# First distances in halves, second quarter of distances ahead of its sums, last marks and last shared output reordered

**Trace summary.** One profiled execution on the slowest core, in us unless ns is written; L12 is line 12 of the kernel. 1 busy time (PEld: TensorE's weight loads), 2 busy tenths in 40 slices (PEclk: granted clock), 3 DMA queues, 4 the chain that ended last, 5 costly groups with the idle time before them and its releaser, 6 DMA issues. The chain is left out here.

```text
span 724.9 us, 11108 instructions
## 1 busy us (share of the span) xinstructions
PE 592.5 (82%) x3567; PEld 474.0 (65%) x3567; DVE 609.4 (84%) x2445; ACT 359.4 (50%) x580; POOL 115.4 (16%) x114
## 2 busy tenths in 40 slices
PE   5588887637757208788999999999999999999994
PEld 3364433312222104377688789999999999999994
DVE  7579999999999889897897827888888888888872
ACT  5653554513214106776411016666666666666651
POOL 3000000000000000100000021333333333333311
PEclk9978999978879757989999999999999999999997
DMA  8232424033100035010710026666666666666311
GB/s 285 54 64 59 58 44 74 0 73 44 22 7 0 0 145 241 2 60 0 260 52 31 30 72 229 219 223 220 225 221 222 222 222 222 224 222 220 87 16 21
DMA packets 65992, 85.06 MB, mean 117 GB/s; under 512 B 42670, under 2 KB 55086, under 8 KB 59406
## 3 DMA queue, kind: packets, MB, share of 16 engines
q1 hardware_dynamic: 59790, 75.70, 32.6%
q0 software_dynamic: 6144, 8.65, 6.1%
HBM read 70.63 MB, written 13.71 MB: 116 GB/s over the span
## 5 line engine op out<-in xcount | busy, mean ns | idle before, releaser
L1579 PE MATMUL gps<-xgT,wt 128*128 128x256 f32 x768 | 113.0, 283 | 1.7 <-PEq L1193 1.7
L1579 PE MATMUL ups<-xgT,wt 128*128 128x256 f32 x768 | 113.0, 283 | 0.0
L1579 PEld LDWEIGHTS gps<-xgT,wt 128*128 128x128 f32 x768 | 101.2, 192 | 2.0 <-issue 2.0
L1579 PEld LDWEIGHTS ups<-xgT,wt 128*128 128x128 f32 x768 | 101.3, 192 | 0.0
L1633 ACT ACTIVATE silE<-gps,bT 128x256 f32<-128x256 f32 x128 | 60.7, 474 | 76.8 <-PE gps L1579 76.2
L1586 PE MATMUL ops<-wt,hidE 128*128 128x256 f32 x768 | 98.2, 284 | 0.0
L1586 PEld LDWEIGHTS ops<-wt,hidE 128*128 128x128 f32 x768 | 93.9, 190 | 0.1
L1673 DVE SCALAR_TENSOR_TENSOR hidden_full<-ups,bT,silE 128x256 f32<-128x256 f32 x128 | 61.6, 481 | 31.4 <-PE ups L1579 22.1
L1554 POOL DMA_INDIRECT out_x<-sout,ids x32 | 55.7, 1741 | 177.6 <-DVE sout L1693 172.8
L474 DVE TENSOR_TENSOR_SCAN rows<-upper,entry_ring,dist 128x33 f32<-128x33 f32 x286 | 79.5, 278 | 5.1 <-DMA dist<-distances 1.8
L1184 POOL DMA_INDIRECT xg<-token_rows,ids x32 | 47.3, 1480 | 130.4 <-DVE ids L1404 112.3
(11 more groups left out here) (308 smaller groups left out, 1065.2 us busy)
## 6 DMA issues: line engine op xcount, KB each, us to landing
wn<-w_experts SPq DMA_DIRECT2D x27, 1024.0 KB, 7.0
raw<-w_experts SPq DMA_DIRECT2D x21, 1024.0 KB, 7.8
distances<-root SPq DMA_DIRECT2D x32, 128.0 KB, 2.4
dist<-distances SPq DMA_DIRECT2D x16, 256.0 KB, 4.6
X<-x SPq DMA_DIRECT2D x4, 512.0 KB, 6.6
C<-in_C SPq DMA_DIRECT2D x1, 2048.0 KB, 13.7
token_rows<-wn SPq DMA_DIRECT2D x1, 2048.0 KB, 7.8
out_x<-sout SPq DMA_DIRECT2D x8, 256.0 KB, 2.1
```

The lines of the kernel that those rows point to most:

```text
L1579: last = nc.tensor.matmul(ps[n % turn][:, :], wt[k][:, w, at:at + P], xgT[k][:, x, kc * CAP:(kc + 1) * CAP], start=(kc == 0 and i == 0), s ...
```

**Old kernel.**

| | us |
|---|---|
| median of 3 runs | 729.03 |
| lowest and highest | 727.11, 729.37 |
| the profiled execution: its time | 726.67 |
| the profiled execution: its span | 724.9 |
| VectorE busy | 609.4 |
| TensorE busy, matmuls | 592.5 |
| ScalarE busy | 359.4 |

**Task.**

```python
D = sqrt(maximum(aa + bb - 2.0 * (a @ b.T), 0))        # per batch: 512 x 512
r = d_ij + minimum(minimum(up, left), diag)            # scanned over rows and columns
i_idx, j_idx, valid = _backtrack(R, T_small, T_large)
expanded = zeros.at[j_idx].add(small[i_idx] * valid)
x = x + tanh(g_xattn[0]) * expanded                    # small = ctx_1024, large = layernorm(x)
...
scores = sigmoid(h @ gate_w.T); topk_score, topk_ids = top_k(scores.T, 256)
eo = silu(xin @ gw + gb) * (xin @ up_w + up_b); eo = eo @ down_w + down_b
out = zeros.at[topk_ids].add(eo * topk_score)
shared = (silu(x @ sh_gate_w.T) * (x @ sh_up_w.T)) @ sh_down_w.T
x = x + tanh(g_ffn[0]) * (out + shared)
```

**Patch.**

1. The first quarter is handled in halves of 256 columns from ScalarE on. The order (half, batch) is given by `ORDER`; SyncE stores and loads in an order of its own, so that the loads for the first piece wait for first halves only. The last store moves behind the stage's end.
2. `number()`, eleven small VectorE operations, moves from the head of the second stage to the first, ahead of `roots(0, 0)`, and its iotas with it.
3. In the second stage TensorE multiplies batch 0 of the second quarter before the sums of squares, and ScalarE puts the squares of quarters 2 and 3 between the inverses of the second quarter.
4. At the last but one piece `lean` stands before the comparison of the last piece.
5. The last output of the shared expert and its store move from `route` to the head of `run_experts`; its PSUM bank stays allocated, and the experts use half of it as `ops1`.

```diff
-def squared_distances(nc, h, q, b, bank, done):
+def squared_distances(nc, h, q, b, bank, done, begin=0, end=S):
...
-        src = bank[here, :]
-        nc.scalar.activation(h["d2"][here, b, :], src[:, ::-1] if side else src, ACT.Relu, bias=h["aa"][here, q * B + b:q * B + b + 1]).then_inc(done, 1)
+        src = bank[here, S - end:S - begin][:, ::-1] if side else bank[here, begin:end]
+        nc.scalar.activation(h["d2"][here, b, begin:end], src, ACT.Relu, bias=h["aa"][here, q * B + b:q * B + b + 1]).then_inc(done, 1)
...
+        HALVES = ((0, S // 2), (S // 2, S))
+        ORDER = ((0, 0), (0, 1), (1, 0), (0, 2), (1, 1), (0, 3), (1, 2), (1, 3))
...
-            for b in range(B):
-                sp.wait_ge(newton, 3 * (b + 1))
-                store_distances(sp, h, 0, b, h["stored"][b])
-                if b < B - 1:
-                    sp.wait_ge(h["stored"][b], 16 * SIDES)
-                    load_distances(sp, h, 0, PIECE, slice(b * SIDES * NK, (b + 1) * SIDES * NK), h["dist_in"][0])
+
+            def store(half, b):
+                sp.wait_ge(newton, 3 * (ORDER.index((half, b)) + 1))
+                store_distances(sp, h, 0, b, h["stored"][b], *HALVES[half])
+
+            def load(b):
+                sp.wait_ge(h["stored"][b], 16 * SIDES)
+                load_distances(sp, h, 0, PIECE, slice(b * SIDES * NK, (b + 1) * SIDES * NK), h["dist_in"][0])
+
+            store(0, 0)
+            store(0, 1)
+            load(0)
+            store(1, 0)
+            store(0, 2)
+            load(1)
+            store(0, 3)
+            load(2)
+            store(1, 1)
+            load(3)
+            store(1, 2)
...
-            inverses(0)
             turned(2)
+            inverses(0, 0)
             sums(2)
-            inverses(1)
+            inverses(0, 1)
             turned(3)
             sums(3)
-            inverses(2)
-            inverses(3)
+            for half, b in ORDER[2:]:
+                inverses(half, b)
...
-            roots(0)
+            number()
+            roots(0, 0)
             turned(3)
-            roots(1)
-            roots(2)
-            roots(3)
+            for half, b in ORDER[1:]:
+                roots(half, b)
...
         @block.sync
         def _(sp):
-            sp.wait_ge(h["stored"][B - 1], 16 * SIDES)
-            load_distances(sp, h, 0, PIECE, slice((B - 1) * SIDES * NK, P), dist_in[0])
+            store_distances(sp, h, 0, B - 1, h["stored"][B - 1], S // 2, S)
+            for b in range(B):
+                sp.wait_ge(h["stored"][b], 2 * 16 * SIDES)
...
             pe.wait_ge(counted, 1)
+            pe.wait_ge(h["ct_rest"], 16)
+            distances(1, 0)
             for q in range(1, Q):
...
                 if q == 1:
-                    for b in range(B):
+                    for b in range(1, B):
                         distances(1, b)
...
                     left_at(q - 1)
+                lean(q)
                 if q == PIECES - 2:
                     compare(q + 1)
-                lean(q)
...
+            squares(1)
             sums(1)
             for b in range(B):
                 inverses(1, b)
+                if b < Q - 2:
+                    squares(b + 2)
...
-            for n in range(2 * B):
+            for n in range(2 * B - 1):
                 sp.wait_ge(so_ready, n + 1)
...
-            take(LAST)
...
             make(LAST)
+            pe.wait_ge(dn_done, 2 * B)
...
-        ops = [ctx.enter_context(nc.psum_tensor(f"ops{i}", [P, D], F32)) for i in range(2)]
+        ops = [ctx.enter_context(nc.psum_tensor("ops0", [P, D], F32)), h["last_down"][:, 0:D]]
...
+            sp.wait_ge(last_ready, 1)
+            sp.dma_start(out.rearrange("(t p) d -> p t d", p=P)[:, NT - 2:NT, :], h["sout"][:, 1, :].rearrange("p (t d) -> p t d", t=2)).then_inc(h["so_out"][1], 16)
...
+            dve.wait_ge(h["so_out"][1], 16 * (B - 1))
+            nc.vector.scalar_tensor_tensor(out=h["sout"][:, 1, :], in0=h["last_down"][:, :], scalar=h["tg"][:, 1:2],
+                                           in1=h["X"][:, NT - 2:NT, :].rearrange("p t d -> p (t d)"), op0=ALU.mult, op1=ALU.add).then_inc(last_ready, 1)
```

More of the change, by code:

```diff
@@ L94, in distance_rows, with store_distances @@
     return bass.AP(h["dd"].tensor, h["dd"].offset + (BEHIND - i) * PITCH + bd * NK * LANE, dims + [[1, S]])
-def store_distances(engine, h, q, b, stored):
+def store_distances(engine, h, q, b, stored, begin=0, end=S):
     for side in range(SIDES):
-        rows = distance_rows(h, b * SIDES + side, (q + 1) * ROWS - 1, [[PITCH, ROWS]])
-        engine.dma_start(rows, h["root"][side * ROWS:(side + 1) * ROWS, b, :]).then_inc(stored, 16)
+        rows = distance_rows(h, b * SIDES + side, (q + 1) * ROWS - 1, [[PITCH, ROWS]])[:, begin:end]
+        engine.dma_start(rows, h["root"][side * ROWS:(side + 1) * ROWS, b, begin:end]).then_inc(stored, 16)
 def load_distances(engine, h, i, n, lanes, landed):
@@ L143, in prepare_distances @@
         pidx_ready = sem("pidx_ready")
-        rows_set = sem("rows_set")
+        rows_set, counted = sem("rows_set"), sem("countedA")
+        HALVES = ((0, S // 2), (S // 2, S))
+        ORDER = ((0, 0), (0, 1), (1, 0), (0, 2), (1, 1), (0, 3), (1, 2), (1, 3))
         block = ctx.enter_context(nc.Block())
@@ L195, in _ @@
             nc.gpsimd.memset(h["half"][:, :], 0.5)
+            nc.gpsimd.iota(h["seen"][:, 0, :], pattern=[[1, P]], base=0, channel_multiplier=0).then_inc(counted, 1)
+            nc.gpsimd.iota(h["column"][:, :], pattern=[[2, W]], base=0, channel_multiplier=0, allow_small_or_imprecise_dtypes=True).then_inc(counted, 1)
+            nc.gpsimd.iota(h["codes"][:, :, :], pattern=[[1, 2], [2, W]], base=0, channel_multiplier=0,
+                           allow_small_or_imprecise_dtypes=True).then_inc(counted, 1)
         @block.scalar
@@ L211, in turned, with inverses @@
                 nc.scalar.activation(XT[:, 0, b, :], bank[4 + KC * (b % 2)][:, :], ACT.Copy, scale=-2.0).then_inc(x_TeA, 1)
-            def inverses(b):
+            def inverses(half, b):
+                columns = slice(*HALVES[half])
                 act.wait_ge(d_done, b + 1)
                 act.wait_ge(aa_ready, b + 1)
-                squared_distances(nc, h, 0, b, bank[b], d_evac)
-                act.wait_ge(d_evac, SIDES * (b + 1))
-                nc.scalar.activation(y[:, b, :], d2[:, b, :], ACT.Abs_reciprocal_sqrt, bias=h["tiny"][:, :]).then_inc(y_ready, 1)
+                squared_distances(nc, h, 0, b, bank[b], d_evac, *HALVES[half])
+                act.wait_ge(d_evac, SIDES * (ORDER.index((half, b)) + 1))
+                nc.scalar.activation(y[:, b, columns], d2[:, b, columns], ACT.Abs_reciprocal_sqrt, bias=h["tiny"][:, :]).then_inc(y_ready, 1)
             def squares(b):
@@ L289, in turned, with roots @@
                 nc.vector.tensor_scalar(out=XT[:, 1, b, :], in0=bank[5 + KC * (b % 2)][:, :], scalar1=-2.0, scalar2=None, op0=ALU.mult).then_inc(x_TeD, 1)
-            def roots(b):
+            def roots(half, b):
+                n = ORDER.index((half, b))
                 for step in range(3):
                     if step == 0:
-                        dve.wait_ge(y_ready, b + 1)
+                        dve.wait_ge(y_ready, n + 1)
                     else:
-                        dve.wait_ge(newton, 3 * b + step)
-                    refine(nc, h, step, b, newton)
+                        dve.wait_ge(newton, 3 * n + step)
+                    refine(nc, h, step, b, newton, slice(*HALVES[half]))
@@ new lines, in number @@
+            def number():
+                seen = h["seen"]
+                dve.wait_ge(counted, 3)
+                lane, side = at[:, 1:2], at[:, 2:3]
+                nc.vector.tensor_scalar(out=seen[:, 1, :], in0=seen[:, 0, :], scalar1=NK - 1, scalar2=None, op0=ALU.bitwise_and)
+                nc.vector.tensor_scalar(out=seen[:, 2, 0:2 * NK], in0=seen[:, 0, 0:2 * NK], scalar1=1, scalar2=None, op0=ALU.logical_shift_right)
+                nc.vector.tensor_scalar(out=h["sign"][:, :], in0=side, scalar1=-2.0 / NK, scalar2=1.0, op0=ALU.mult, op1=ALU.add)
+                nc.vector.tensor_scalar(out=at[:, 3:4], in0=lane, scalar1=2.0 * W, scalar2=None, op0=ALU.mult)
+                link(nc.vector.tensor_scalar(out=at[:, 4:5], in0=side, scalar1=2.0 * (S - 1) / NK, scalar2=None, op0=ALU.mult))
+                nc.vector.tensor_scalar(out=h["over"][:, :], in0=seen[:, 1, :], scalar1=at[:, 0:1], scalar2=None, op0=ALU.is_le)
+                nc.vector.tensor_scalar(out=h["far"][:, :], in0=seen[:, 2, 0:2 * NK], scalar1=at[:, 0:1], scalar2=-BIG, op0=ALU.is_equal, op1=ALU.mult)
+                nc.vector.tensor_scalar(out=h["own"][:, :], in0=seen[:, 1, 0:NK], scalar1=lane, scalar2=None, op0=ALU.is_equal)
+                nc.vector.tensor_scalar(out=h["column"][:, :], in0=h["column"][:, :], scalar1=at[:, 3:4], scalar2=at[:, 4:5], op0=ALU.add, op1=ALU.subtract)
```

(20 more changed lines are left out.)

**Estimate beforehand.** The prediction took a serial chain to bound the kernel where the change acts, so only shortening it counts. First scan 2.8, last marks 0.6 and shared output 1.1 us sum to 4.5 us, giving 724.5 us, range 721.8 to 727.2.

**After the run.** The edit hardly moved the run time (-0.46%).

| | before | after |
|---|---|---|
| median | 729.34 us (12 runs, 726.47 to 731.43) | 725.36 us (12 runs, 723.56 to 727.01) |
| profiled execution: its time | 726.67 | 725.37 |
| profiled execution: its span | 724.9 | 723.6 |
| VectorE busy | 609.4 | 610.8 |
| TensorE busy, matmuls | 592.5 | 594.8 |

The ratio of after to before is 0.9954, 95% interval 0.9940 to 0.9969: 0.46% faster, which of 729.34 us is 3.4 us (2.3 to 4.4).

What follows compares the result with a forecast made beforehand.

Steps and rivals of the forecast that it cites:

- First scan 2.8 us earlier, at 39.6: First stage: the first piece's last load no longer waits for the last store or stage change; VectorE's scan starts 2.8 us earlier.
- The second quarter should be ready for its corrections, as before: Second stage: the second quarter's results were expected in time for their corrections, as before; no size was given.
- The gain of the first stage lasts to the end: From first scan to the kernel's end: not stated in the prediction, whose sum counts the 2.8 us in full.
- Last marks, 0.6 us: Before the last ScalarE mark, where VectorE stands 1.47 us: moving the preceding mark into ScalarE's idle time saves 0.6 us.
- Shared output to experts, 1.1 us: Start of the expert stage: with the last shared output and its store moved there, expert matmuls start 1.1 us earlier.
- The other side: First stage: half-size issues queue on SyncE, stage and load end 4 us later, giving 731.5 us; slower by over 0.3%: 0.03.

**Why the prediction was right, and where it was not.**

The forecast was 724.5 us, 4.5 us less, as the sum of three gains: 2.8 us from an earlier first scan, 0.6 from an earlier last mark, 1.1 from matmuls that start earlier in the expert stage. Measured were 725.36 us and a ratio of 0.9954 (0.9940 to 0.9969), 3.4 us less. Direction and total held. Of the steps, the first was sized too small, and two things that the sum took for granted did not hold.

**Main cause.** Most of the gain hangs on the new order of TensorE's and ScalarE's work at the head of the second stage, by which the steps, which now start earlier, are not stopped at once. The number that shows it: the whole change measured 725.29 us (ratio 0.9950) beside 727.36 us (ratio 0.9988, interval 0.9967 to 1.0008) for the whole change without that order. The latter starts its steps as early, and then VectorE stands 1.80 us at 50.72 for the second quarter's first inverse root. The earlier start alone, with the numbering moved, gave a ratio of 1.0000 (0.9982 to 1.0017), and the two changes at the end of the steps and ahead of the experts gave 0.9989 (0.9972 to 1.0005) alone. These gains add up, with the 0.38% between the two kernels above, to the whole, so the runs don't show that the parts are worth more together. The new order alone was not run. What speaks against a gain by it alone is that VectorE did not wait for the second quarter in the old kernel; that is argued and not shown. The path from the order to the end is seen in one pair of traces only: with it the last scan started at 230.99 us, without it at 233.57. In the other trace of the whole change it started at 233.75, and the lead arose only behind the last scan.

**First scan 2.8 us earlier, at 39.6.** The mechanism was right and the size too small: the scan starts at 38.58 us instead of 42.36 in one trace and at 39.06 in another, 3.8 and 3.3 us earlier. I had given the new load the 4.1 us that the old one took from issue to the first scan. Issued at 35.79 it had landed by the stage change, less than 2.8 us later, and the stage change was what the scan waited for. One term went the other way: halves were to cost ScalarE 0.45 us per batch more than a whole, and cost 0.8 (two squared distances and a root took 0.96 plus 0.51 us per half, 1.39 plus 0.72 in whole rows), so it ended at 34.47 us and not near 33.4. That cost little: the first half of batch 3 was stored at 32.81 us, where 32.6 had been forecast. What sets the stage's end is SyncE, which issues without a pause from there on and begins its last stores at 36.41 us.

**The second quarter should be ready for its corrections, as before.** This is the step that failed, in its reason: the quarter was ready, but not as before. I gave the new order of the second stage no term in the sum. But the second quarter was ready only because of it: with the order undone, its first inverse root came at 49.97 us, and the corrections wanted it at 48.92. In the old kernel it was ready 3.7 us before its use (47.77 plus 0.72 us, against 52.19). In the kernel with the order undone VectorE wanted it 3.3 us earlier, and it came 2.2 us later, 1.6 of them because the stage in which it is made began later (38.69 us instead of 37.08): 5.5 us against a reserve of 3.7, which leaves the wait of 1.8. With the new order it was ready 1.5 us before its use in one trace and 0.3 us in the other. Of the 2.1 us by which the root came earlier with the order in one trace (47.87 us), 1.0 is TensorE's earlier start. The rest is its clock, which between 38 and 48 us was 0.50 of full speed with the order undone and 0.67 and 0.81 in the two traces with it; that the order is what raises the clock was not tested by itself.

**The gain of the first stage lasts to the end.** That was taken for granted, and the runs show that it depends. TensorE, with the comparisons and the third quarter's products, runs close behind VectorE, and VectorE now meets it. In one trace of the change four new waits of 1.94 us in total between 86 and 104 us, three of them for the third quarter's inverse roots, and a wait longer by 0.94 us at 189 left 0.15 us of the 3.8 at the last scan; in the other one wait of 0.40 us was left and 2.9 of 3.3 us arrived. The two differ in TensorE's clock between 53 and 67 us: granted 0.67 and 0.74 of full speed there against 0.87 and 0.88, that is more or less time at 1.2 GHz instead of 2.4. Leaving out TensorE's sums of squares in that stretch does little for the start of the comparisons: a kernel without those of two quarters measured 723.71 us (ratio 0.9940, 0.9919 to 0.9960, not distinct from the change), and its first comparison still waited, until 57.01 us, for ScalarE's copy behind the second quarter's inverse roots.

**Last marks, 0.6 us.** Right, and it holds in every trace, once it is read from the right place. From the first product of the last comparison to VectorE's use of the last mark the three traces with the old order take 4.81, 4.82 and 4.83 us, the five with the new one 4.08 to 4.09: 0.73 us less. The idle time of VectorE, from which I had read it, does not show this. It was 1.47 and 4.10 us in two executions of the kernel before, 0.73 and 2.33 in two of the change, and 2.70 with the two late reorderings alone, since it depends on how far TensorE is behind and on how early VectorE comes. I had read one execution's idle time as if it were the kernel's.

**Shared output to experts, 1.1 us.** The wait went as forecast: TensorE's idle time ahead of the experts fell from 1.67 to 0.58 us, 1.09 less, in every trace that has this part, and stayed 1.67 in those without. But part of it was given back before. From the last mark's use to the first expert product the traces without this part take 191.10, 191.68 and 191.35 us, those with it 190.65, 190.90, 190.59, 190.51 and 191.20, in the mean 0.6 us less. Why not 1.1 stays open. That the rest of the kernel passes the gain on held: from the first expert product to the end it is 293.2 to 293.3 us in all eight traces.

**The other side,** 731.5 us by a queue of half-size issues on SyncE, did not come. The half-size issues did queue up, with 1.09 and 1.17 us a pair, and the stage ended later, but by 1.2 us and not 4 (ScalarE starts the next stage at 38.26 instead of 37.08), and the load that the first scan needs stood ahead of the last stores.

**The sum in the runs.** The forecast was 1.1 us too large. The last marks bring 0.7 us, the shared output about 0.6, and what is left for the earlier steps is about 2.1 us, where 2.8 had been forecast and the first scan was earlier by 3.3 to 3.8. Of that lead one trace has lost 3.6 us at the last scan, another 0.4. That the total came out so near is in part luck: a first term that was too small stood against a loss in the steps that had no term. From the times alone I can't split 3.4 us into its terms more finely than the intervals of the single parts allow, about 1.3 us either way.

The Trainium skill, in "TensorE: Matmul & The Clock Gate", Part 1, says that the array's clock is throttled by default and released by activity, and that the number of slow matmuls differs from run to run of the same kernel. The traces agree with the second: between 215 and 230 us the granted clock was 0.86 and 0.73 in two executions of the kernel before.

**What to carry to other kernels.**

When a serial chain is started earlier, every engine that feeds it later loses the same slack: read for each feeder how long before its use its result is there, and move that work forward with the start, or the gain is given back at the first feeder that is late. An idle TensorE at a stage's head should be given work that doesn't wait for another engine: in all eight traces it began this stage at half clock (0.50), and where it began with such work the clock was up sooner. And where one kernel's runs spread by more than the gain that is sought, one trace gives the mechanism but not the size; a second trace of the unchanged kernel shows which waits are the kernel's and which the execution's. A stretch from one engine's start to another's use, like the 4.81 and 4.09 us of the last marks, can be steadier than the idle time at its end.

**What the runs showed of the hardware.**

- The same kernel, on the same inputs, had waits of 1.47 and 4.10 us at the same place, with its first scan at 42.36 and 42.37 us. Of the 4.5 us between its two profiled executions 2.6 were this wait and 3.9 had arisen by its end; TensorE's granted clock between 215 and 230 us was 0.86 in one and 0.73 in the other.
- Two stores of half rows took SyncE 1.09 and 1.17 us to issue, two of whole rows 1.14.
- Two small integer operations of the numbering, over 128x128 and 128x32 elements, took 1.21 and 1.09 us on VectorE while GpSimd was filling tiles, and 0.22 and 0.17 us in their new place, where GpSimd is idle. The timeline of the kernel before:

```profile
37.56 0.52 POOL L442 MEMSET into<- 128x31 f16 x3
37.65 1.21 DVE L571 TENSOR_SCALAR seen<-seen 128x128 int32<-128x128 int32 x1 [3.44 <-POOL codes L439]
37.80 1.09 DVE L572 TENSOR_SCALAR seen<-seen 128x32 int32<-128x32 int32 x1
```

  and of the kernel after:

```profile
19.73 0.22 DVE L326 TENSOR_SCALAR seen<-seen 128x128 int32<-128x128 int32 x1
19.86 0.17 DVE L327 TENSOR_SCALAR seen<-seen 128x32 int32<-128x32 int32 x1
```

  The Trainium skill, in "SBUF — State Buffer", "SBUF: two separate sides", says that VectorE and GpSimd share a pair of ports which the one that starts first holds for a whole instruction while the other blocks, where VectorE's operation is in a mode that uses two ports, or has two inputs in SBUF and GpSimd's reads SBUF too. The rows agree in that the slow ones lie beside GpSimd's; whether they are in such a mode no row shows, and that the ports are the cause was not tested. Before the change this cost nothing, since VectorE waited for its distances behind the numbering anyway.
